# Vision tower layer with a top-2 expert FFN on one core: weight units moved within the expert loop, and the front and the router put in another order

## The chip, the cores and the metric

One core of one Trainium2 chip runs the whole layer in a single launch. The metric is device time in microseconds (us). Before the change it was 357.76 us, the median of 3 runs (357.52 to 359.44).

## What is computed

The reference takes 8 images of 3 x 64 x 64 and gives 8 x 257 rows of 192 values:

1. **Tokens.** Patches of 1, 2 and 4 pixels are gathered in Hilbert order, projected to 64 values for each level, the two coarse levels are interpolated to 256 positions, and the three are fused by a 192 x 192 matrix. A class row goes in front.
2. **Convolution.** After a layer norm each of the 192 channels is convolved with a kernel of its own, built from 64 complex exponentials. The kernel program does it as a transform, a product and an inverse transform. The result is added to the rows.
3. **Experts.** After a second layer norm each row goes to the 2 best of 8 experts by its logits; each expert is 192 to 768, gelu, 768 to 192, weighted by the row's gates. The result is added to the rows.

## The kernel before

Every engine has one hand-written list of instructions, and semaphores tie the lists together. Nothing is scheduled by a planner: an engine works through its list in order, and a wait holds all that stands behind it. SyncE (SP) issues nearly all direct DMAs, POOL the indirect ones.

**Front.** POOL gathers patches: 2 for the coarse level, 8 for the middle one, and 16 for each half of the positions of the fine level (L581). PE transposes and projects the coarse level (`y2_ps`) and the middle one (`t1_ps`, `y1_ps`), then fuses both into PSUM (`z_ps`). ACT regroups the fine patches by image (`by_image`, L698), PE turns them (`turn_level0`, L1345), ACT copies them back (`turned`, L705), and `fused` multiplies (PE L1381) and copies to h (ACT L728), half by half. The convolution's kernel runs beside it: ACT makes sines (`xsines`) and 32 envelopes (`xenvelopes`, L656), DVE multiplies them in four parts (`part_done`, L929), PE makes K (L1374), DVE spreads it to kd (L992), PE regroups it (L1401) and transforms it into khat (L1407 to 1413). Between these PE takes 18 pieces of the weights (`bounds`, L1311) for the trace product that fixes the fp16 scales (`squares`, L1416).

**Transforms.** For four pairs of images, PE transforms u, DVE multiplies with khat (`products`), PE transforms back, DVE adds to h and takes statistics (`second_stats`, L1092), POOL takes the root.

**Router.** For each pair ACT normalizes (`second_norm`, L790), PE turns x (`turn_x`) and multiplies it with the gate weights (`logit_strips`), ACT copies the strips (`strips`, L817), PE turns them back (`logits_back`), DVE copies the logits (`pair_logits`, L1109). The 257th rows, one for each image, follow on their own. Then DVE picks the two experts, counts, and builds the index of 40 blocks of 128 rows (L1179 to 1252), nearly alone.

**Loop.** For 40 blocks POOL gathers rows from `x_rows` in HBM (L612), PE turns them (`turn_rows`), multiplies up (`up`, L1559), turns the hidden values (`turn_hidden`, L1582) and multiplies down (L1569, L1574); ACT does gelu and a scaled fp16 copy hh (L854, L857), DVE the fp16 rest hl (`hidden`, L1279) and the gated output (L1272), POOL adds the rows to `out` (L621).

**Weights of the loop.** Each expert has three units: two of w_fc and one of w_proj, 24 in all. A unit is loaded in f32, ACT writes its fp16 high half (`high_parts`, L773), DVE the low half (`low_parts`, L1051), which counts up `piece_low`. `READY_UNITS` is 9: units 0 to 8 are converted before the loop, and `UNIT_SLOTS` gives blocks 1 to 7 the rest, two or three a block, ahead of that block's other work on ACT and DVE. The units share buffers: expert 3 takes those of expert 1, and so on (`UNIT_ROOM`), so a load waits for the low half of the unit that had the buffer before. This is on SP (L521 to 558), cut to what matters:

```
for n in range(3 * e, 3 * e + 3):
    before = [m for m in range(e) if UNIT_ROOM[m] == UNIT_ROOM[e]]
    if before:
        sp.wait_ge(piece_low, 3 * before[-1] + n % 3 + 1)
...
unit_loads_of(3)
sp.wait_ge(h2_ready, B)
...
sp.wait_ge(gates_ready, 1)
...
```

For units 9, 10 and 11 the wait is for 4, 5 and 6 low halves. Behind `unit_loads_of(3)` in SP's list stand the three stores of h to `out` (L547, L548), the three stores of the normalized rows and gates to `x_rows` (L553, L554), and the loads for experts 4 to 7. POOL's first gather of the loop waits for the index, and for all three stores of `x_rows` (`x_out`, L627).

Of the kernel before, what the change touches and what calls it, by code (L numbers as in the profile page):

```python
# [34 lines left out]
P = 128  # L35
B, CH, IMG = 8, 3, 64
D = 192
# [32 lines left out]
READY_UNITS = 9  # L70
UNIT_SLOTS = {i: (7 + 2 * i, 8 + 2 * i) for i in range(1, 7)} | {7: (21, 22, 23)}
# [107 lines left out]
def vit_layer(nc, t, out):  # L179

    with ExitStack() as ctx:
# [3 lines left out]
        def sem(name):  # L185
            return ctx.enter_context(nc.semaphore(name))
# [249 lines left out]
        xt_ps, xt_sb, logit_ps = sem("xt_ps"), sem("xt_sb"), sem("logit_ps")  # L436
        strip_ps, strip_sb, lg_ready = sem("strip_ps"), sem("strip_sb"), sem("lg_ready")
# [202 lines left out]
        def _(act):  # L640
# [33 lines left out]
            def level12_patches():  # L674
# [4 lines left out]
                act.wait_ge(t1_ps, 1)  # L679
                nc.scalar.activation(t1.rearrange("p b s -> p (b s)"), pf[0:96, 2048:3072], ACT.Copy).then_inc(t1_sb, 1)  # L680

            def level12():
# [4 lines left out]
                nc.scalar.activation(y2t[:, :, F0:], ps[0:EMB, 3, 0:B * 16].rearrange("p (b s) -> p b s", b=B),  # L687
                                     ACT.Identity, bias=tb[:, 1:2]).then_inc(y2_sb, 1)
                act.wait_ge(y1_ps, 1)
                nc.scalar.activation(y1t.rearrange("p b s -> p (b s)"), ps[0:EMB, 6, 0:512],  # L690
                                     ACT.Identity, bias=tb[:, 0:1]).then_inc(y1_sb, 1)
# [26 lines left out]
            def khat_inputs():  # L718

                act.wait_ge(kt_ps, 1)  # L720
                nc.scalar.activation(kt_sb.rearrange("p g b c -> p (g b c)"), ps[:, 6, 0:2 * D],
                                     ACT.Copy).then_inc(kt_ready, 1)
                act.wait_ge(khat_ps, 1)
                nc.scalar.activation(khat[:, :, :].rearrange("p (x y) d -> p x (y d)", x=2), ps[:, 4:6, 0:2 * D], ACT.Copy)
                nc.scalar.activation(k0[:, :, :].rearrange("p k d -> p (k d)"), ps[0:B, 6, 0:2 * D],
                                     ACT.Copy).then_inc(khat_ready, 1)

            def fused(half):  # L728

                for c in range(4):  # L730
                    act.wait_ge(h_ps, 4 * half + c + 1)
                    ins = nc.scalar.activation(h[:, half, 2 * c:2 * c + 2, :].rearrange("p b d -> p (b d)"),
                                               ps[:, 4 * half + c, 0:2 * D], ACT.Copy)
# [17 lines left out]
            level12_patches()  # L751
            xsines(0)
            xsines(1)
            xsines(2)
            xsines(3)
            level12()
            xenvelopes()
            level12_fused()
            by_image(0)
            turned(0, 0, B)  # L760
            fused(0)
            khat_inputs()
# [80 lines left out]
            act.wait_ge(xt_ps, B // 2 + 1)  # L843
            nc.scalar.activation(xt_last[:, 0], ps[:, 6, 0:B], ACT.Copy)
            nc.scalar.activation(xt_last[0:D2, 1], ps[0:D2, 7, 0:B], ACT.Copy).then_inc(xt_sb, 1)
# [20 lines left out]
        def _(dve):  # L866
# [110 lines left out]
            dve.wait_ge(zs_ps, 1)  # L977
            v.tensor_copy(z_shared[ROW0:P, :], ps[ROW0:P, 6, 0:D]).then_inc(zs_sb, 1)
# [3 lines left out]
            part_done(3)  # L982
            dve.wait_ge(zs_sb, 1)
# [26 lines left out]
            own.inc(v.tensor_copy(ident16[:, :], ident))  # L1010

# [142 lines left out]
            low_parts(3, 4)  # L1154
# [5 lines left out]
            low_parts(5)  # L1160
# [5 lines left out]


            own.inc(v.tensor_copy(ltri16[:, :], C["ltri"]))
            own.inc(v.memset(ones16[:, :], 1.0))
            own.inc(v.memset(ohb16[:, TILES], 0.0))  # L1170
# [112 lines left out]
            low_parts(6, 7, 8)  # L1283
            turned(0, 0)
            gates(0)
            turned(1, 1)
            gates(1)
            hidden(0)
            for i in range(1, NBLK):
                low_parts(*UNIT_SLOTS.get(i, ()))  # L1290
                if i + 1 < NBLK:
                    turned(i + 1, (i + 1) % 2)
                    gates(i + 1)
                output(i - 1)
                hidden(i)
# [4 lines left out]
        def _(pe):  # L1300
# [23 lines left out]
            pe.wait_ge(byb1_ready, 1)  # L1324
            for b in range(B):
                k = 2048 + b * P
                ins = nc.tensor.transpose(pf[0:96, k:k + P], byb1[:, b].rearrange("p g c -> p (g c)"), ident)
            ins.then_inc(t1_ps, 1)
# [6 lines left out]
            ins.then_inc(y2_ps, 1)  # L1335
            for n in range(4, 7):
                bounds(n)
# [43 lines left out]
            def fused(half):  # L1381

                for c in range(4):
                    if half:
                        pe.wait_ge(t0_sb, 2 + c)
                    for m in range(2):
                        at = P * half
                        ins = mm(ps[:, 4 * half + c, m * D:(m + 1) * D], lhsT=tok[:, 2 * c + m, at:at + P],
                                 rhs=zt[:, 2 * c + m, :], start=True, stop=True)
# [13 lines left out]
            ins.then_inc(kt_ps, 1)  # L1403

# [9 lines left out]

            pe.wait_ge(trace_ready, 1)
# [15 lines left out]
            def transform(c):  # L1431

                pe.wait_ge(u_ready, c + 1)
                for f in range(2):
                    if c:
                        pe.wait_ge(prod_ready, 2 * c + f - 1)
                    for k in range(2):
# [79 lines left out]
            logit_strips(2)  # L1517
            logits_back(2)
            turn_x(3)
            logit_strips(3)  # L1520
            logits_back(3)
            pe.wait_ge(xlast_ready, 1)
            pe.wait_ge(lg_ready, B // 2)
            nc.tensor.transpose(ps[:, 6, 0:B], x_last[:, 0:P], ident[0:B, 0:B])
            nc.tensor.transpose(ps[0:D2, 7, 0:B], x_last[:, P:D], ident[0:B, 0:B]).then_inc(xt_ps, 1)
            pe.wait_ge(xt_sb, B // 2 + 1)
            mm(ps[0:B, 7, 0:NE], lhsT=xt_last[:, 0], rhs=wga[:, 0:NE], start=True, stop=False)
            mm(ps[0:B, 7, 0:NE], lhsT=xt_last[0:D2, 1], rhs=wgb[:, 0:NE], start=False, stop=True).then_inc(logit_ps, 1)
# [132 lines left out]
```

## Time and profile before

| | |
|---|---|
| median of 3 runs | 357.76 us (357.52 to 359.44) |
| the profiled execution | 357.56 us, span 355.7 us |
| mean granted TensorE clock | 0.89 |
| busy share of the span | PE 76%, DVE 65%, POOL 53%, ACT 48% |

The span is what the trace covers; 1.9 us lie around it. Busy shares are means over stages that are bound by different engines, so the rows further down are taken from single stretches. A row of a timeline gives start and duration in us, engine, source line, what is written and read, the number of instructions, and in brackets how long the engine stood idle before it and what ended that.

### The profile page before, as it was taken

How to read it: one execution, taken by the hardware profiler on the slowest of the kernel's cores; microseconds unless marked ns; L12 is line 12 of the kernel's file. 1: busy time of each engine (PE TensorE's matmuls, PEld its weight loads, DVE VectorE, ACT ScalarE, POOL GpSimd, SP SyncE). 2: the span in 40 equal slices, each digit the busy share in tenths (PEclk: the TensorE clock that was granted, in tenths of full speed). 3: DMA queues.
4: the chain of work that ended last, by engine and by line, in shares of the span. 5: the costliest groups of instructions: out<-in, count | busy, mean ns of one | idle time of the engine just before them, and what ended most of it. 6: DMA issues, size and time to landing. Idle time of an engine off the chain costs nothing.

```text
span 355.7 us, 7094 instructions
## 1 busy us (share of the span) xinstructions
PE 272.1 (76%) x2334; PEld 205.9 (58%) x2334; DVE 232.5 (65%) x535; ACT 171.8 (48%) x269; POOL 188.2 (53%) x151
## 2 busy tenths in 40 slices
PE   0523983978999997312278988999999999999960
PEld 0412943856555654112156766878887888788840
DVE  4999977245799987699649896445544554455430
ACT  5957676325450387510057784444444444444430
POOL 3888788760201333500607765667665766666431
PEclk9975585999999999555599999999999999999996
DMA  4993190830605223756447512333242333231300
GB/s 127 309 292 134 19 348 12 276 100 2 155 1 157 68 87 90 217 179 191 110 149 200 138 26 36 48 51 50 32 56 45 47 41 53 41 50 18 32 2 0
DMA packets 22815, 35.46 MB, mean 100 GB/s; under 512 B 5350, under 2 KB 16092, under 8 KB 22782
## 3 DMA queue, kind: packets, MB, share of 16 engines
q1 hardware_dynamic: 13406, 26.77, 24.5%
q0 software_dynamic: 9088, 7.65, 14.3%
q10 hardware_dynamic: 288, 0.59, 0.5%
q8 instruction: 22, 0.36, 0.4%
q14 instruction: 11, 0.09, 0.1%
HBM read 29.40 MB, written 7.16 MB: 103 GB/s over the span
## 4 chain that ended last, share of the span: by engine, by line
PE 64%; DVE 17%; ACT 9%; DMA 5%; issue 3%; POOL 0%; POOLq 0%; DVEq 0%; SPq 0%
PE ps L1559 18%; PE ps L1574 10%; PE ps L1582 7%; PE ps L1481 6%; PE ps L1569 5%; PE ps L1440 4%; ACT wroom L659 2%; DMA stage<-w_proj 2%; DVE wroom L1056 2%; PE ps L1333 2%; PE ps L1551 2%; ACT wroom L670 2%; PE ps L1350 2%; PE ps L1318 1%; DVE sroom L1231 1%
## 5 line engine op out<-in xcount | busy, mean ns | idle before, releaser
L621 POOL DMA_INDIRECT out<-sroom,idx x40 | 63.4, 1586 | 55.8 <-DVE sroom L1272 33.9
L1559 PE MATMUL ps<-wroom,sroom 128*128 x400 | 72.9, 330 | 5.8 <-DVE sroom L1257 3.4
L1279 DVE SCALAR_TENSOR_TENSOR sroom<-ps,wsc,sroom 128x768 f16<-128x768 f32 x40 | 40.7, 1018 | 41.6 <-ACT sroom L857 41.6
L612 POOL DMA_INDIRECT sroom<-x_rows,idx x40 | 46.5, 1163 | 34.4 <-DVE idx L1248 22.5
L857 ACT ACTIVATE sroom<-ps,wsc 128x768 f16<-128x768 f32 x40 | 36.0, 900 | 54.5 <-PE ps L1582 54.5
L854 ACT ACTIVATE sroom<-ps,wsc 128x768 f32<-128x768 f32 x40 | 35.9, 898 | 48.8 <-PE ps L1559 48.8
L1559 PEld LDWEIGHTS ps<-wroom,sroom 128*128 128x128 f16 x400 | 38.5, 99 | 29.9 <-issue 9.3
L581 POOL DMA_INDIRECT sroom<-px,id_sb x32 | 43.2, 1349 | 9.8 <-issue 9.8
L1574 PE MATMUL ps<-wroom,sroom 128*128 x480 | 46.5, 247 | 0.2 <-DVE sroom L1279 0.2
L1574 PEld LDWEIGHTS ps<-wroom,sroom 128*128 128x128 f16 x480 | 37.5, 98 | 3.1 <-issue 0.5
L588 POOL TENSOR_TENSOR rstd<-veps,mhalf 128x2 f32<-128x2 f32 (+3 forms) x11 | 9.7, 882 | 51.2 <-DVE veps L972 51.0
L1272 DVE TENSOR_SCALAR sroom<-ps,gate 128x192 f32<-128x192 f32 x40 | 16.7, 418 | 29.8 <-PE ps L1574 28.4
L1582 PE MATMUL ps<-cst,sroom 128*128 128x128 f32 x240 | 33.0, 274 | 1.4 <-ACT sroom L854 1.4
L1582 PEld LDWEIGHTS ps<-cst,sroom 128*128 128x128 f32 x240 | 26.3, 141 | 2.2 <-ACT sroom L854 2.1
L1569 PE MATMUL ps<-wroom,sroom 128*128 x240 | 26.6, 246 | 1.1 <-ACT sroom L857 1.1
L1440 PE MATMUL ps<-uroom,fwd_sb 128*128 128x384 f32 x64 | 21.5, 489 | 0.8 <-DVE sroom L1086 0.8
L1481 PE MATMUL ps<-sroom,inv_sb 128*128 128x384 f32 x64 | 21.5, 488 | 0.0
L1569 PEld LDWEIGHTS ps<-wroom,sroom 128*128 128x128 f16 x240 | 19.5, 98 | 1.6 <-issue 1.3
L1440 PEld LDWEIGHTS ps<-uroom,fwd_sb 128*128 128x128 f32 x64 | 12.0, 190 | 9.7 <-DVE sroom L1086 1.4
L1551 PE MATMUL ps<-ident,sroom 128*128 128x128 f16 x120 | 13.4, 221 | 5.3 <-DMA sroom<-x_rows,idx 5.3
L1257 DVE COPY sroom<-ps 128x384 f16<-128x384 f16 x40 | 13.9, 348 | 4.5 <-PE ps L1551 4.5
L1481 PEld LDWEIGHTS ps<-sroom,inv_sb 128*128 128x128 f32 x64 | 11.9, 190 | 8.1 <-issue 0.7
(272 smaller groups left out, 451.2 us busy)
## 6 DMA issues: line engine op xcount, KB each, us to landing
stage<-w_fc SPq DMA_DIRECT2D x5, 512.0 KB, 5.4
stage<-w_proj SPq DMA_DIRECT2D x5, 512.0 KB, 5.9
stage<-w_proj SPq DMA_DIRECT2D x4, 576.0 KB, 4.9
uroom<-w_fc SPq DMA_DIRECT2D x4, 512.0 KB, 8.5
uroom<-w_proj SPq DMA_DIRECT2D x4, 512.0 KB, 4.4
x_rows<-sroom SPq DMA_DIRECT2D x2, 800.0 KB
sroom<-w_fc SPq DMA_DIRECT2D x4, 384.0 KB, 3.3
sroom<-w_fc SPq DMA_DIRECT2D x8, 192.0 KB, 4.4
```

The costliest lines, as they stand in the source:

```text
L581: nc.gpsimd.indirect_dma_start(raw0[:, half, g * B * 3:(g + 1) * B * 3], None, t["px0"], bass.IndirectOffsetOnAxis(ap=id0[:, half * GP + g ...
L612: nc.gpsimd.indirect_dma_start(xs[:, r, :], None, x_rows, bass.IndirectOffsetOnAxis(ap=idx[:, i:i + 1].bitcast(U32), axis=0), bounds_check ...
L621: nc.gpsimd.indirect_dma_start(out_rows, bass.IndirectOffsetOnAxis(ap=idx[:, i:i + 1].bitcast(U32), axis=0), o_sb[:, i % O_RING, :], None, ...
L854: nc.scalar.activation(hs[:, par].rearrange("p (k n) -> p k n", k=2), ps[:, 0:2, 0:H // 2], ACT.Gelu_apprx_tanh, scale=fc_back).then_inc(h ...
L857: nc.scalar.activation(hh[:, par].rearrange("p (k n) -> p k n", k=2), ps[:, 2:4, 0:H // 2], ACT.Copy, scale=h_scale).then_inc(hh_ready, 1)
L1279: v.scalar_tensor_tensor(out=hl[:, par].rearrange("p (k n) -> p k n", k=2), in0=ps[:, 2:4, 0:H // 2], scalar=h_scale, in1=hh[:, par].rearr ...
L1440: ins = mm(ps[:, 2 * f + k, 0:2 * D], lhsT=fwd[:, m, kt * P:(kt + 1) * P], rhs=u[:, m, 2 * c:2 * c + 2, :], start=m == 0, stop=m == 1)
L1481: ins = mm(ps[:, y_bank(c) + lt, 0:2 * D], lhsT=inv[:, kt, lt * P:(lt + 1) * P], rhs=yhat[:, kt, 2 * c:2 * c + 2, :], start=kt == 0, stop= ...
L1559: ins = mm(ps[:, half, 0:H // 2], lhsT=x3[:, par, x * P:(x + 1) * P], rhs=fc16[:, bass.ds(e * H + (w * N_FC + half * (H // 2)), H // 2)], ...
L1569: mm(ps[:, 5 + par, 0:D], lhsT=hh[:, par, k * P:(k + 1) * P], rhs=pj16[:, bass.ds(e * HT * D + (N_PJ + k * D), D)], start=k == 0, stop=False)
L1574: ins = mm(ps[:, 5 + par, 0:D], lhsT=hidden[:, par, k * P:(k + 1) * P], rhs=pj16[:, bass.ds(e * HT * D + k * D, D)], start=False, stop=k = ...
L1582: ins = nc.tensor.transpose(ps[:, 2 + k // 3, (k % 3) * P:(k % 3 + 1) * P], hs[:, par, k * P:(k + 1) * P], ident)
```

## The change

All is order, apart from the banks of PSUM in the second `fused` and in the last rows' logits, and one new semaphore `last_logit_ps`. SP's and POOL's lists stay as they are.

- ACT, PE, front: PE does the coarse level ahead of t1's transposes. ACT does the sines, the copies for the coarse level and t1, then the envelopes, then y1, `by_image(0)`, the zt copy, the copy of K, `turned(0)`, `fused(0)`, and the khat copies behind it.
- PE makes K right behind z, and `turn_level0(0)` and `fused(0)` come after K's regroup. `fused(1)` uses banks 0 to 3 and no longer waits for khat or the scales.
- DVE takes `part_done` ahead of the z_shared copy, and makes three small routing constants early.
- Router: ACT's `second_norm(3)` comes ahead of `strips(2)`; the last rows' transposes and logits come ahead of strips and `logits_back(3)`. Low halves 3 and 4 move from ahead of `second_stats(3)` to behind `pair_logits(2)`, low half 5 from there to behind the routing.
- Loop: 11 units instead of 9 are converted ahead of it; the others go two a block, one behind gelu (ACT) or ahead of `hidden` (DVE), one behind hh (ACT) or ahead of `output` (DVE).

```
-READY_UNITS = 9
-UNIT_SLOTS = {i: (7 + 2 * i, 8 + 2 * i) for i in range(1, 7)} | {7: (21, 22, 23)}
+READY_UNITS = 11
+def units_beside(i):
+    first = READY_UNITS + 2 * i
+    return [n for n in (first, first + 1) if n < UNITS]
...
-            level12_patches()
-            xsines(0)
...
-            level12()
+            level1_patches()
+            for k in range(4):
+                xsines(k)
+            level2()
             xenvelopes()
+            level1()
+            by_image(0)
             level12_fused()
-            by_image(0)
+            khat_inputs()
             turned(0, 0, B)
             fused(0)
-            khat_inputs()
+            khat_copies()
             by_image(1)
...
             x_turned(2)
+            second_norm(3)
             strips(2)
-            second_norm(3)
             x_turned(3)
+            act.wait_ge(xt_ps, B // 2 + 1)
+            nc.scalar.activation(xt_last[:, 0], ps[:, 2, 0:B], ACT.Copy)
+            nc.scalar.activation(xt_last[0:D2, 1], ps[0:D2, 3, 0:B], ACT.Copy).then_inc(xt_sb, 1)
+            x_high(B // 2)
             strips(3)
-            high_parts(6, 7)
-            x_high(B // 2)
...
-            high_parts(8)
+            high_parts(*range(6, 9))
...
             nc.scalar.activation(rs[:, 5], rs[:, 4], ACT.Exp).then_inc(gexp_ready, 1)
+            high_parts(9, 10)
...
                                      ACT.Gelu_apprx_tanh, scale=fc_back).then_inc(hs_ready, 1)
+                high_parts(*units_beside(i)[0:1])
                 act.wait_ge(ht_ps, i + 1)
...
+                high_parts(*units_beside(i)[1:2])
...
-                high_parts(*UNIT_SLOTS.get(i, ()))
                 gelu(i, i % 2)
...
-            dve.wait_ge(zs_ps, 1)
-            v.tensor_copy(z_shared[ROW0:P, :], ps[ROW0:P, 6, 0:D]).then_inc(zs_sb, 1)
             part_done(0)
             part_done(1)
             part_done(2)
             part_done(3)
+            dve.wait_ge(zs_ps, 1)
+            v.tensor_copy(z_shared[ROW0:P, :], ps[ROW0:P, 6, 0:D]).then_inc(zs_sb, 1)
...
             mean_times_root(2, n2, norm_ready)
-            low_parts(3, 4)
             n3 = second_stats(3)
...
             pair_logits(2)
-            low_parts(5)
+            low_parts(3, 4)
...
+            dve.wait_ge(last_logit_ps, 1)
+            own.inc(v.tensor_copy(lg[0:B, 2 * B], ps[0:B, 2, P:P + NE]))
             pair_logits(3)
-            own.sync()
-            dve.wait_ge(logit_ps, B // 2 + 1)
-            own.inc(v.tensor_copy(lg[0:B, 2 * B], ps[0:B, 7, 0:NE]))
...
-            low_parts(6, 7, 8)
+            low_parts(5, 6, 7)
             turned(0, 0)
             gates(0)
+            low_parts(8, 9, 10)
             turned(1, 1)
             gates(1)
             hidden(0)
+            low_parts(*units_beside(0)[0:1])
             for i in range(1, NBLK):
-                low_parts(*UNIT_SLOTS.get(i, ()))
...
+                low_parts(*units_beside(i - 1)[1:2])
                 output(i - 1)
+                low_parts(*units_beside(i)[0:1])
                 hidden(i)
...
-            turn_level0(0)
-
-            for n in range(10, 14):
-                bounds(n)
             pe.wait_ge(ytab_ready, 1)
             pe.wait_ge(xtab_ready, 4)
-            pe.wait_ge(t0_sb, 1)
             pe.wait_ge(zs_sb, 1)
...
-            pe.wait_ge(z_sb, 2)
-            pe.wait_ge(edge_zero, 3)
-            fused(0)
-            for n in range(14, 2 * BOUND_PIECES):
+            for n in range(10, 13):
                 bounds(n)
...
             ins.then_inc(kt_ps, 1)
+            turn_level0(0)
+            for n in range(13, 15):
+                bounds(n)
+            pe.wait_ge(t0_sb, 1)
+            pe.wait_ge(z_sb, 2)
+            pe.wait_ge(edge_zero, 3)
+            fused(0)
...
+            for n in range(15, 2 * BOUND_PIECES):
+                bounds(n)
             pe.wait_ge(trace_ready, 1)
...
             turn_level0(1)
+            fused(1)
             pe.wait_ge(khat_ready, 1)
-            pe.wait_ge(scale_ready, 1)
-            fused(1)
 
             pe.wait_ge(last_ready, 1)
-            pe.wait_ge(h_sb, 5)
...
```

## Rows read from the trace of the kernel before

**Rows 1.** Chain that ended last: shares of the span by engine; one piece (start, us).

```profile
PE 64%; DVE 17%; ACT 9%; DMA 5%; issue 3%; POOL 0%; POOLq 0%; DVEq 0%; SPq 0%
...
64.70 7.92 DMA stage<-w_proj
```

**Rows 2.** Timeline of ACT in the front.

```profile
48.98 8.21 ACT L659 ACTIVATE wroom<-sroom 128x192 f32<-128x192 f32 x32
57.09 1.42 ACT L695 ACTIVATE sroom<-ps 64x1536 f32<-64x1536 f32 x1
```

**Rows 3.** Timeline of DVE in the front.

```profile
51.14 1.76 DVE L932 TENSOR_TENSOR wroom<-wroom 128x1536 f32<-128x1536 f32 x1 [1.85 <-ACT wroom L659]
...
67.49 0.62 DVE L992 TENSOR_SCALAR wroom<-ps,cst 128x384 f32<-128x384 f32 x1 [6.73 <-PE ps L1376]
...
79.79 0.16 DVE L1062 COPY wsc<-ps 128x2 f32<-128x2 f32 x1 [3.46 <-PE ps L1416]
```

**Rows 4.** Timeline of POOL: the sixteenth and the thirty-second gather of fine patches.

```profile
51.82 1.90 POOL L581 DMA_INDIRECT sroom<-px,id_sb  x1 [0.30 <-issue]
...
75.08 0.94 POOL L581 DMA_INDIRECT sroom<-px,id_sb  x1 [0.30 <-issue]
```

**Rows 5.** Timeline of PE: both turn_level0; then 60 to 61 us (PEclk is last but two).

```profile
59.05 3.65 PE L1350 MATMUL ps<-cst,hroom 128*48 128x128 f32 x16 [7.41 <-ACT hroom L701]
...
81.27 1.92 PE L1350 MATMUL ps<-cst,hroom 128*48 128x128 f32 x16 [1.52 <-ACT hroom L701]
...
60.00:61.00 1.00, 1.00 (x6) 0.95 (x5) 0.77 (x1) 0.00 (x0) 0.90 (x1) 0.50 0.13 12
```

**Rows 6.** Timeline of DVE from the router to the loop.

```profile
131.69 2.92 DVE L1056 SCALAR_TENSOR_TENSOR wroom<-sroom,wsc,wroom 128x768 f16<-128x768 f32 x2
...
142.57 1.40 DVE L1056 SCALAR_TENSOR_TENSOR wroom<-stage,wsc,wroom 128x1152 f16<-128x1152 f32 x1
...
148.68 0.15 DVE L1174 COPY lg<-ps 8x8 f32<-8x8 f32 x1 [1.75 <-PE ps L1528]
...
171.55 3.27 DVE L1056 SCALAR_TENSOR_TENSOR wroom<-uroom,wsc,wroom 128x768 f16<-128x768 f32 x3
```

**Rows 7.** Timeline of SP's queue: issues, with the time that issuing took.

```profile
143.99 0.33 SPq L534 DMA_DIRECT2D stage<-w_proj  x1
144.42 1.04 SPq L547 DMA_DIRECT2D out<-hroom  x2
...
155.09 0.99 SPq L553 DMA_DIRECT2D x_rows<-sroom  x2
```

**Rows 8.** SP's waits: us in total, times, longest us.

```profile
SPq L534 <- DVE wroom L1056: 12.1, 4, 8.2
```

**Rows 9.** Windows of 2 us; the last two columns are DMA share and GB/s.

```profile
148.00:150.00 2.00, 0.34 (x4) 0.20 (x4) 1.12 (x5) 1.32 (x4) 0.68 (x2) 0.50 1.10 374
...
152.00:154.00 2.00, 0.63 (x7) 0.63 (x8) 1.79 (x8) 1.18 (x2) 0.00 (x0) 0.50 0.02 5
...
158.00:160.00 2.00, 0.00 (x0) 0.00 (x0) 1.93 (x5) 0.00 (x0) 0.00 (x0) 0.50 1.04 335
```

**Rows 10.** DVE's index and POOL's first gather; landing times of all of line L612.

```profile
170.31 0.18 DVE L1248 CAST idx<-idx_f 128x40 int32<-128x40 f32 x1
...
171.31 1.10 POOL L612 DMA_INDIRECT sroom<-x_rows,idx  x1 [22.49 <-DVE idx L1248]
...
DMA to landing us min/median/max: 2.2/2.7/6.3
```

**Rows 11.** Timeline of PE: up of blocks 1, 2, 3 and 8.

```profile
181.81 1.80 PE L1559 MATMUL ps<-wroom,sroom 128*128 x10 [0.73 <-issue]
...
186.18 1.80 PE L1559 MATMUL ps<-wroom,sroom 128*128 x10 [0.27 <-issue]
...
191.37 1.80 PE L1559 MATMUL ps<-wroom,sroom 128*128 x10 [0.83 <-DVE sroom L1257]
...
215.46 1.80 PE L1559 MATMUL ps<-wroom,sroom 128*128 x10 [0.53 <-DVE sroom L1257]
```

More of the change, by code:

```diff
@@ L436, in vit_layer @@
         xt_ps, xt_sb, logit_ps = sem("xt_ps"), sem("xt_sb"), sem("logit_ps")
+        last_logit_ps = sem("last_logit_ps")
         strip_ps, strip_sb, lg_ready = sem("strip_ps"), sem("strip_sb"), sem("lg_ready")
@@ L672, in xturns, with level1_patches @@
                 ins.then_inc(xturn_ready, 1)
-            def level12_patches():
+            def level1_patches():
                 act.wait_ge(raw1_in, 16 * 8)
@@ L678, in level12_patches, with level2 @@
                                      ACT.Copy).then_inc(byb1_ready, 1)
-                act.wait_ge(t1_ps, 1)
-                nc.scalar.activation(t1.rearrange("p b s -> p (b s)"), pf[0:96, 2048:3072], ACT.Copy).then_inc(t1_sb, 1)
-            def level12():
+            def level2():
                 act.wait_ge(tokw_in, 16 * TOKEN_LOADS)
@@ L688, in level12, with level1 @@
                                      ACT.Identity, bias=tb[:, 1:2]).then_inc(y2_sb, 1)
+                act.wait_ge(t1_ps, 1)
+                nc.scalar.activation(t1.rearrange("p b s -> p (b s)"), pf[0:96, 2048:3072], ACT.Copy).then_inc(t1_sb, 1)
+            def level1():
                 act.wait_ge(y1_ps, 1)
@@ L722, in khat_inputs, with khat_copies @@
                                      ACT.Copy).then_inc(kt_ready, 1)
+            def khat_copies():
                 act.wait_ge(khat_ps, 1)
@@ L732, in fused @@
                     ins = nc.scalar.activation(h[:, half, 2 * c:2 * c + 2, :].rearrange("p b d -> p (b d)"),
-                                               ps[:, 4 * half + c, 0:2 * D], ACT.Copy)
+                                               ps[:, c, 0:2 * D], ACT.Copy)
                     ins.then_inc(h_sb if half else h_copied, 1)
@@ L1010, in _ @@
             own.inc(v.tensor_copy(ident16[:, :], ident))
+            own.inc(v.tensor_copy(ltri16[:, :], C["ltri"]))
+            own.inc(v.memset(ones16[:, :], 1.0))
+            own.inc(v.memset(ohb16[:, TILES], 0.0))
             def first_stats(c):
@@ L1165, in _ @@
             own.inc(v.tensor_copy(ids16, C["ids"]))
-            own.inc(v.tensor_copy(ltri16[:, :], C["ltri"]))
-            own.inc(v.memset(ones16[:, :], 1.0))
-            own.inc(v.memset(ohb16[:, TILES], 0.0))
+            own.sync()
+            dve.wait_ge(last_logit_ps, 1)
+            own.inc(v.tensor_copy(lg[0:B, 2 * B], ps[0:B, 2, P:P + NE]))
             pair_logits(3)
-            own.sync()
-            dve.wait_ge(logit_ps, B // 2 + 1)
-            own.inc(v.tensor_copy(lg[0:B, 2 * B], ps[0:B, 7, 0:NE]))
             dve.wait_ge(lg_ready, B // 2)
@@ L1323, in _ @@
                 bounds(n)
[L1324 to L1328, printed above, removed]
             pe.wait_ge(tokw_in, 16 * TOKEN_LOADS)
@@ L1335, in _ @@
             ins.then_inc(y2_ps, 1)
+            pe.wait_ge(byb1_ready, 1)
+            for b in range(B):
+                k = 2048 + b * P
+                ins = nc.tensor.transpose(pf[0:96, k:k + P], byb1[:, b].rearrange("p g c -> p (g c)"), ident)
+            ins.then_inc(t1_ps, 1)
             for n in range(4, 7):
@@ L1387, in fused @@
                         at = P * half
-                        ins = mm(ps[:, 4 * half + c, m * D:(m + 1) * D], lhsT=tok[:, 2 * c + m, at:at + P],
+                        ins = mm(ps[:, c, m * D:(m + 1) * D], lhsT=tok[:, 2 * c + m, at:at + P],
                                  rhs=zt[:, 2 * c + m, :], start=True, stop=True)
                     ins.then_inc(h_ps, 1)
-            pe.wait_ge(z_sb, 2)
-            pe.wait_ge(edge_zero, 3)
-            fused(0)
-            for n in range(14, 2 * BOUND_PIECES):
+            for n in range(10, 13):
                 bounds(n)
@@ L1436, in transform @@
                         pe.wait_ge(prod_ready, 2 * c + f - 1)
+                    else:
+                        pe.wait_ge(h_sb, 6 + 2 * f)
                     for k in range(2):
@@ L1517, in _ @@
             logit_strips(2)
+            turn_x(3)
+            pe.wait_ge(xlast_ready, 1)
+            nc.tensor.transpose(ps[:, 2, 0:B], x_last[:, 0:P], ident[0:B, 0:B])
+            nc.tensor.transpose(ps[0:D2, 3, 0:B], x_last[:, P:D], ident[0:B, 0:B]).then_inc(xt_ps, 1)
             logits_back(2)
-            turn_x(3)
             logit_strips(3)
+            pe.wait_ge(xt_sb, B // 2 + 1)
+            mm(ps[0:B, 2, P:P + NE], lhsT=xt_last[:, 0], rhs=wga[:, 0:NE], start=True, stop=False)
+            mm(ps[0:B, 2, P:P + NE], lhsT=xt_last[0:D2, 1], rhs=wgb[:, 0:NE], start=False, stop=True).then_inc(last_logit_ps, 1)
             logits_back(3)
[L1522 to L1528, printed above, removed]
             pe.wait_ge(oh_ready, 1)
```

6 lines of the change are left out of this document (removed).

## The prediction

> **What bounds the kernel now.** I read the chain of work that ended last first, then each engine's timeline around the places that the diff edits, and the SP queue's own timeline last. Three stretches matter. The chain lies mostly on TensorE [rows 1], because the loop over 40 blocks is PE work back to back. Ahead of the loop it changes hands: in the front (0 to 89 us) ACT, PE and the patch gathers take turns; from 148.68 us DVE works alone through the routing; and then it is a DMA, the first gather of x_rows, on which the loop waits. In the loop a block starts every 4.5 us or so up to block 8, longer where DVE ends the wait [rows 11].
>
> What the reader should see before adding up anything is the SP queue. It issues in program order, and between 143.99 and 157 us it holds, one behind the other, the load of unit 11, three stores of the base rows to out, and three stores of x_rows. The load of unit 11 goes out at 143.99 [rows 7]. Low half 5 on DVE ends at 142.57 + 1.40 = 143.97 [rows 6]. That is no accident: unit 11 takes over unit 5's buffer, so SP waits there for the sixth low half, 8.2 us at the longest [rows 8]. Today nobody notices, since the stores go out long before POOL needs x_rows.
>
> **The change, part by part.**
>
> *Front.* The envelopes on ACT (8.21 us, starting at 48.98 [rows 2]) no longer stand behind t1's transposes and y1. PE does level 2 first, so ACT can start them after its four sines and two copies, about 7 us earlier. The four products on DVE then no longer wait: the first had 1.85 us of waiting [rows 3], the others a little each, so the tables are ready some 2.5 us sooner, less the 0.36 of the z_shared copy now behind them. The K product also no longer stands behind turn_level0(0). Against this, by_image(0) now stands ahead of the zt copy, and has to wait for the sixteenth patch gather: it is issued at 51.82 and ends at 53.7 today [rows 4], and will be about 1.5 us later because the DVE products that lengthen it come earlier. With landing that is some 57.5, then 1.42 for zt [rows 2] and 1.76 for DVE's sum, so that kd starts near 61.5 rather than 67.49 [rows 3].
>
> This gain of 6 us hardly reaches the second half. From kd to the second turn_level0 it takes 81.27 - 67.49 = 13.8 us today [rows 3, 5]. Off this come the wait for the last weight piece, whose load ended at 72.62 [rows 1], about 2.5 us behind kd, and some 2 us of copies on ACT that now run beside PE. Onto it come, between kd and that point, turn_level0(0) (1.92 us at 81.27, 3.65 at 59.05 [rows 5]), its copy (estimated at 1), the first fused product (estimated at 2.8, 1.92 x 192 / 128, the columns of its 16 matmuls), and three weight pieces with the trace product (estimated at 3). That is 18.0, and the start at 79.5 rather than 81.27. by_image(1) sets a floor: the last patch gather is issued at 75.08 and lasts 0.94 [rows 4], so the earliest start is 78.1 (a gain of 3.2). The other end is a loss of 1.5: PE waits twice for some 2 to 3 us between z and kd, and after the 7.41 us wait at 59.05 its granted clock was 0.50, the lower of its two levels [rows 5]. I take 1.5 us gained, near the sum, less part of one cold step. Dropping khat_ready, scale_ready and h_sb 5 from fused(1) frees nothing: PE's order is full there. The three memsets and casts of the routing (0.44 us) move beneath DVE's 3.46 us wait at 79.79 [rows 3]: nothing.
>
> *Router.* Low halves 3 and 4 took 2.92 us ahead of the last tiles' statistics [rows 6]; they now stand behind pair 2's logits. Low half 5, 1.40 us, leaves the stretch. The last row's logits stand ahead of strips(3), so DVE's 1.75 us wait at 148.68 goes [rows 6]. At most this is 1.75 + 1.40 = 3.15 us. Back in come the two low halves at 3.27 - 1.40 = 1.87 us (the same kinds at 171.55 [rows 6]), which gives 3.15 - 1.87 = 1.3; the earlier statistics add a little, since ACT's norm of tile 3 moves ahead of strips(2). I take 1.6, with ends of 0.5 and 3.15. Late next is DVE itself, with the two low halves and xs's memset.
>
> *What is queued behind the moved low half.* The change lets low_parts(5) run after start_ready, in front of 6 and 7. In the frame of before, that is 171.55 [rows 6]. SP is not touched: it sits at unit 11 until 171.55 + 1.40 = 172.95, with the base stores and the x_rows stores behind it, and POOL's first gather waits for x_out. From the end of low half 5 to the end of that traffic it took today from 143.97 to 152.0, where the DMA engines fall still [rows 9]: 8.0 us for unit 11 and the base rows. The x_rows stores then had to wait for the gates and went out at 155.09 [rows 7]; now they follow in the ring at once. They are 2 x 128 x 8 x 800 B and 8 x 800 B, 1.645 MB, and at the 335 GB/s of their own stretch today [rows 9] take 4.9 us. The gather comes 0.8 us after its release, as today from 170.49 to 171.31 [rows 10]. So it starts at 172.95 + 8.0 + 4.9 + 0.8 = 186.65 rather than 171.31: **+15.3 us**, from which the earlier gains come off, since they move DVE's whole chain.
>
> How far could those 12.9 us shrink? All seven transfers are 3.81 MB by their shapes. At the best rate of these windows, 374 GB/s [rows 9], they take 10.2 us, and some 0.5 from issue to the first byte: 2.2 less. The Trainium skill (DMA: Bandwidth & Descriptors, Anatomy of one DMA) states a fixed 2.0 us and then 436 GB/s; as an estimate by that page the seven would need 10.7 us, and the sum would be 2.2 us smaller. That rate is above every one of the windows, so the trace speaks against it; the 12.9 stand.
>
> *The first gather.* Gathers land in 2.2 to 6.3 us, 2.7 in the middle [rows 10]. Today the first one flies alone. After the change expert 4's unit loads are in the ring right behind x_rows and share the engines. Ends: 0 and 3.6; I take 2.0, past the middle since the traffic is certain.
>
> *Loop.* Units 9 and 10 are converted before it; 11 to 23 go two to a block, one half behind gelu and one behind the hh copy on ACT, and DVE's low halves are split in the same manner. A high half (about 0.9) fits after gelu while PE does turn_rows, down and turn_hidden. DVE's waits before an up go. What stays is PE's own 4.5 us a block up to block 8, a little over 186.18 - 181.81 = 4.4 [rows 11], with the register load in front of each up. Blocks 1 to 7 take 215.46 - 181.81 = 33.65 us now, and 7 x 4.5 = 31.3 then: 2.4 saved. Ends: 3.5 saved, or 2 lost if ACT's high half delays the hh copy.
>
> **Sum.** -1.5 (front) - 1.6 (router) + 15.3 (SP) + 2.0 (gather) - 2.4 (loop) = +11.8. The profiled execution took 357.56 us (span 355.7 and 1.9 around it), 0.2 below the median of 357.76. Forecast: 369.4 us.
>
> **Rivals.**
> 1. *The stores are not held* (faster). Place: SP's wait in front of unit 11. If it were met before the routing, only the gains count: 357.56 - 1.5 - 1.6 - 2.4 = 352.1 us. The point from which it decides: the sixth low half has to come before about 157, that is 14 us ahead of where DVE's program has it. For it speaks that ACT has high half 5 done early; against it the 0.02 us between low half 5 and the load [rows 6, 7], and that no other instruction raises the count. Chance 0.05.
> 2. *The ring moves faster*. The seven transfers at 374 GB/s throughout, 2.2 us less: 367.2 us. Against it, the stretch of x_rows stays at 335 [rows 9]. The Trainium skill's rule named above would give this time. Chance 0.12.
> 3. *The loop is starved as well*. Loads 17 to 23 wait for low halves that now begin only behind turned(0), and a high half in front of the hh copy holds hh, hl and down whenever its unit is late. At the 5.2 us of the blocks that DVE ended (191.37 - 186.18 [rows 11]) instead of 4.5, seven blocks cost 4.9 more: 374.5 us. Against it: SP issues loads 12 to 16 without a wait once the base rows have landed. Chance 0.13.
> 4. *Gains cancel the stall* (no change). They would have to reach 17 us where their upper ends, 3.2 + 3.15 + 3.5, come to 10. Chance 0.03.
>
> The forecast itself has 0.67. Its unknown terms reach from about -4 to +5 us around it, seldom all at once; the range is 364.0 to 374.0, which takes in rival 2 and most of the forecast's own, and leaves out rivals 1, 4 and half of 3. A measurement of this kernel tells about 0.5% (1.8 us) from no change. Faster: 0.05; within: 0.03; slower: 0.92.
>
> **What would show it.** In the changed kernel's profile: the SP load of unit 11 right behind a low half that runs after the routing, with the seven transfers in one unbroken stretch; POOL's first gather waiting some 12 to 15 us beyond the index; a second turn_level0 start near 79.8; the routing's first reduction about 3 us earlier; ups 4.5 us apart in blocks 1 to 7. A gather that follows the index within 1 us would prove the main step wrong, whatever the total.

## The result and the profile after

The kernel with the change takes 370.84 us, the median of 4 runs (369.80 to 372.15), against 358.06 us for the kernel before in the same series (357.52 to 359.44). The ratio is 1.035, 95% interval 1.031 to 1.040: slower by 12.8 us. The forecast was 369.4 us, within 364.0 to 374.0, and slower. The profiled execution took 370.56 us, span 368.8, so 13.0 more than the one of before (357.56).

The shares of the new chain come first, then the piece of it that tells what the loop waited for (start and duration, us; SPq is SP's queue of DMA issues):

```profile
PE 57%; POOL 15%; DVE 9%; DMA 7%; issue 6%; SPq 2%; ACT 1%; POOLq 0%; DVEq 0%
...
165.90 1.34 DVE wroom L1072
168.76 3.13 SPq L554
171.99 1.07 SPq L559
173.10 0.87 SPq L559
174.01 7.09 DMA x_rows<-sroom
181.99 7.75 DMA sroom<-x_rows,idx
```

SP's queue is on the path now [rows 1 had 0%], and the path runs through it as the prediction said: low half 5 (L1072), then the stores of `out` (L554), the stores of `x_rows` (L559), the gather. The timeline of DVE around the index shows where low half 5 went:

```profile
164.58 0.18 DVE L1258 CAST idx<-idx_f 128x40 int32<-128x40 f32 x1
...
165.81 1.41 DVE L1072 SCALAR_TENSOR_TENSOR wroom<-stage,wsc,wroom 128x1152 f16<-128x1152 f32 x1
167.14 1.94 DVE L1072 SCALAR_TENSOR_TENSOR wroom<-uroom,wsc,wroom 128x768 f16<-128x768 f32 x2
190.40 0.36 DVE L1267 COPY sroom<-ps 128x384 f16<-128x384 f16 x1 [21.31 <-PE ps L1563]
```

The index is 5.7 us earlier than before [rows 10], but low half 5 ends at 167.22, and DVE then stands idle for 21.31 us. SP's queue and its longest wait (last column) answer to [rows 7, 8]:

```profile
167.25 0.33 SPq L540 DMA_DIRECT2D stage<-w_proj  x1
167.68 1.04 SPq L553 DMA_DIRECT2D out<-hroom  x2
168.76 3.13 SPq L554 DMA_DIRECT2D out<-h_last  x1
171.99 1.98 SPq L559 DMA_DIRECT2D x_rows<-sroom  x2
174.01 2.59 SPq L560 DMA_DIRECT2D x_rows<-sroom  x1
176.73 1.10 SPq L535 DMA_DIRECT2D hroom<-w_fc  x1
```
```profile
SPq L540 <- DVE wroom L1072: 41.7, 5, 24.5
```

The load of unit 11 goes out 0.03 us after low half 5, and six stores that have no use for it follow. The windows of that stretch (last two columns: DMA share, GB/s) are full from 170 on [rows 9]:

```profile
168.00:170.00 2.00, 0.00 (x0) 0.00 (x0) 1.08 (x2) 0.00 (x0) 0.00 (x0) 0.50 0.86 157
170.00:172.00 2.00, 0.00 (x0) 0.00 (x0) 0.00 (x0) 0.00 (x0) 0.00 (x0) 0.50 1.02 358
...
178.00:180.00 2.00, 0.00 (x0) 0.00 (x0) 0.00 (x0) 0.00 (x0) 0.00 (x0) 0.50 1.11 322
180.00:182.00 2.00, 0.00 (x0) 0.00 (x0) 0.00 (x0) 0.00 (x0) 0.01 (x1) 0.50 1.02 295
...
184.00:186.00 2.00, 0.00 (x0) 0.00 (x0) 0.00 (x0) 0.00 (x0) 1.39 (x2) 0.50 1.02 369
```

POOL's first gather, and PE's first transposes and ups of blocks 0, 1 and 8, answer to [rows 10, 11]:

```profile
181.99 1.10 POOL L618 DMA_INDIRECT sroom<-x_rows,idx  x1 [40.07 <-DMA x_rows<-sroom]
```
```profile
189.88 0.48 PE L1563 MATMUL ps<-ident,sroom 128*128 128x128 f16 x3 [26.54 <-DMA sroom<-x_rows,idx]
191.84 3.38 PE L1571 MATMUL ps<-wroom,sroom 128*128 x10 [1.48 <-issue]
...
197.79 1.80 PE L1571 MATMUL ps<-wroom,sroom 128*128 x10 [0.70 <-issue]
...
228.43 1.79 PE L1571 MATMUL ps<-wroom,sroom 128*128 x10
```

In the kernel before, the first transposes and the up of block 0 were:

```profile
174.33 0.48 PE L1551 MATMUL ps<-ident,sroom 128*128 128x128 f16 x3 [5.26 <-DMA sroom<-x_rows,idx]
176.13 3.08 PE L1559 MATMUL ps<-wroom,sroom 128*128 x10 [1.33 <-DVE sroom L1257]
```

The gather starts 10.7 us later than before and is in use 7.89 us after its start, where it was 3.02 before (171.31 to 174.33). From the up of block 1 to that of block 8 it is 30.64 us rather than 33.65. The front and the end of the router gained (PE, ACT's `by_image(1)`, POOL, then DVE; to [rows 4, 5, 6]):

```profile
77.25 0.38 PE L1429 MATMUL ps<-squares,cst 128*128 128x2 f32 x2 [0.97 <-DVE squares L1022]
77.77 1.92 PE L1363 MATMUL ps<-cst,hroom 128*48 128x128 f32 x16
```
```profile
77.04 0.59 ACT L710 ACTIVATE hroom<-sroom 128x384 f32<-128x384 f32 x1 [1.04 <-DMA sroom<-px,id_sb]
```
```profile
74.35 0.94 POOL L587 DMA_INDIRECT sroom<-px,id_sb  x1 [0.30 <-issue]
```
```profile
138.96 0.19 DVE L1128 COPY lg<-ps 128x32 f32<-128x32 f32 x1 [0.93 <-PE ps L1485]
139.06 2.58 DVE L1072 SCALAR_TENSOR_TENSOR wroom<-sroom,wsc,wroom 128x768 f16<-128x768 f32 x2
...
142.92 0.15 DVE L1183 COPY lg<-ps 8x8 f32<-8x8 f32 x1
...
143.20 0.30 DVE L1191 TENSOR_REDUCE rs<-lg 128x17 f32<-128x136 f32 x1
```

The row of before for the last of these is:

```profile
148.93 0.30 DVE L1181 TENSOR_REDUCE rs<-lg 128x17 f32<-128x136 f32 x1
```

The second `turn_level0` starts 3.5 us earlier. The first reduction starts 5.7 us earlier, of which 2.2 arise in the router, all of them behind pair 2's logits (138.96 to 143.20, before 142.47 to 148.93); the copy of the last rows' logits (L1183), which waited 1.75 us before [rows 6], waits no more.

### The profile page after: what moved, and what is told of

Read it like the earlier page. It is cut to its first block, busy times and chain, and to the rows that moved or that the text cites. A ratio compares the mean times of both kernels' runs of the same rounds, so it can differ in the third digit from the quotient of the medians.

```text
span 368.8 us, 7092 instructions
## 1 busy us (share of the span) xinstructions
PE 275.5 (75%) x2334; PEld 208.2 (56%) x2334; DVE 231.2 (63%) x535; ACT 172.5 (47%) x269; POOL 184.2 (50%) x151
## 3 DMA queue, kind: packets, MB, share of 16 engines
q0 software_dynamic: 9088, 7.65, 13.9%
## 4 chain that ended last, share of the span: by engine, by line
PE 57%; POOL 15%; DVE 9%; DMA 7%; issue 6%; SPq 2%; ACT 1%; POOLq 0%; DVEq 0%
PE ps L1571 18%; POOL sroom L587 11%; PE ps L1586 11%; PE ps L1594 7%; PE ps L1494 6%; PE ps L1581 5%; PE ps L1453 4%; POOL sroom L583 3%; DMA sroom<-x_rows,idx 2%; DMA x_rows<-sroom 2%; PE ps L1563 2%; DMA id_sb<-id 1%; DVE sroom L1241 1%; DVE wroom L1072 1%; SPq L554 1%
## 5 line engine op out<-in xcount | busy, mean ns | idle before, releaser
L627 POOL DMA_INDIRECT out<-sroom,idx x40 | 64.3, 1607 | 59.7 <-DVE sroom L1282 41.1
L618 POOL DMA_INDIRECT sroom<-x_rows,idx x40 | 44.2, 1105 | 52.0 <-DMA x_rows<-sroom 40.1
L587 POOL DMA_INDIRECT sroom<-px,id_sb x32 | 42.1, 1316 | 9.7 <-issue 9.7
L1563 PEld LDWEIGHTS ps<-ident,sroom 128*128 128x128 f16 x120 | 10.2, 100 | 31.9 <-issue 27.0
```

What stands on the lines that cost most here:

```text
L587: nc.gpsimd.indirect_dma_start(raw0[:, half, g * B * 3:(g + 1) * B * 3], None, t["px0"], bass.IndirectOffsetOnAxis(ap=id0[:, half * GP + g ...
L618: nc.gpsimd.indirect_dma_start(xs[:, r, :], None, x_rows, bass.IndirectOffsetOnAxis(ap=idx[:, i:i + 1].bitcast(U32), axis=0), bounds_check ...
L627: nc.gpsimd.indirect_dma_start(out_rows, bass.IndirectOffsetOnAxis(ap=idx[:, i:i + 1].bitcast(U32), axis=0), o_sb[:, i % O_RING, :], None, ...
```

## The experiments

The question was whether one moved low half really makes the whole loss, how large its pieces are, and what the rest of the change is worth without it. Each ratio is to the kernel before in the same series; its medians were 358.89 us (experiments 1 to 4), 358.55 (5 and 6) and 358.98 (7 and 8).

**1. Low half 5 back ahead of the routing** (the changed kernel otherwise).

```
-            low_parts(3, 4)
+            low_parts(3, 4, 5)
...
-            low_parts(5, 6, 7)
+            low_parts(6, 7)
```

> The changed kernel with low half 5 moved back to the router, right behind low halves 3 and 4, and all else as changed. Theory (SP's list holds the base stores and the x_rows stores behind the load of unit 11, which waits for low half 5): unit 11's load goes out near 142 us, the first gather follows the index within 1 us, and with the front, the router and the loop keeping their gains the time falls to about 350.5 us. Rival A (the late low half costs by its place on DVE, not through SP): about 369 to 371 us. Rival B (the unit loads of experts 4 and 5 crowd the stores and gathers wherever they stand): 355 to 358 us.

Measured: 350.66 us (4 runs, 350.13 to 351.43), ratio to before 0.978 (0.975 to 0.981). POOL's first gather:

```profile
166.64 1.10 POOL L618 DMA_INDIRECT sroom<-x_rows,idx  x1 [25.17 <-DVE idx L1258]
```

It waits for the index again (165.64 + 0.18), and PE uses its rows 2.95 us after its start. One argument in each of two calls turns 12.8 us of loss into some 8 us of gain.

**2. Low half 5 left where the change puts it, but SP's list changed**, so that nothing stands behind the load of unit 11 that the gather needs.

```
-            unit_loads_of(3)
+            unit_loads_of(3, (0, 1))
...
-            for e in range(4, NE):
+            unit_loads_of(4)
+            unit_loads_of(3, (2,))
+            for e in range(5, NE):
                 unit_loads_of(e)
```

> The changed kernel with one edit on SP alone: the load of unit 11 stands behind the three x_rows stores and the loads of expert 4, while low half 5 stays behind the routing. Theory (order of SP's list): 349 to 351 us, first gather within 1 us of the index. Rival A (place of low half 5 on DVE): still about 370 us. Rival B (crowding): 355 to 358 us.

Measured: 349.02 us (348.72 to 349.88, 4 runs), ratio 0.974 (0.971 to 0.976). From SP's queue, and POOL's first gather:

```profile
142.89 1.34 SPq L553 DMA_DIRECT2D out<-hroom  x2
...
149.37 0.99 SPq L559 DMA_DIRECT2D x_rows<-sroom  x2
...
167.28 0.33 SPq L540 DMA_DIRECT2D stage<-w_proj  x1
```
```profile
165.60 1.10 POOL L620 DMA_INDIRECT sroom<-x_rows,idx  x1 [23.67 <-DVE idx L1260]
```

Unit 11's load still goes out at 167.28, and it costs nothing there. So it is not the late low half nor the late load that cost, but the stores queued behind the load's wait. This version beats both kernels, by 9.9 us the one before.

**3. The kernel before with that one move** (low half 5 behind the routing, nothing else).

```
-            low_parts(5)
...
-            low_parts(6, 7, 8)
+            low_parts(5, 6, 7, 8)
```

> The kernel before with one edit: low half 5 behind the routing, in front of low halves 6 to 8; front, router and loop as before. Theory: the first gather starts some 14.8 us behind low half 5's end (about 187.7 us instead of 171.3) and lands late, so 374 to 379 us. Rival A without SP: low half 5's own 1.4 us, so 357 to 359 us.

Measured: 379.75 us (379.69 to 380.95, 4 runs), ratio 1.060 (1.057 to 1.063), a little above what was expected. Low half 5 ends at 173.18, and then POOL and PE show:

```profile
188.05 1.10 POOL L612 DMA_INDIRECT sroom<-x_rows,idx  x1 [39.02 <-DMA x_rows<-sroom]
```
```profile
196.13 0.48 PE L1550 MATMUL ps<-ident,sroom 128*128 128x128 f16 x3 [26.84 <-DMA sroom<-x_rows,idx]
```

14.87 us from low half 5's end to the gather, and 8.08 from its start to its use: the same two pieces as in the changed kernel (14.77 and 7.89), so both belong to the move and not to its company.

**4. The first gather without company.** In the changed kernel SP waits for that gather's landing before it issues the loads of experts 4 to 7.

```
+            sp.wait_ge(xs_in[0], 16)
             for e in range(4, NE):
                 unit_loads_of(e)
```

> The changed kernel, with SP waiting for the first gather to land before it issues the unit loads of experts 4 to 7. If the late landing of the first gather (7.9 us from its start to PE's first transpose, against 3.0 before) is the unit loads' doing: 3.0 us again, and 366 to 367 us in all if the loop does not starve for unit 12. Rival (it lands late because x_rows was just written, or for POOL's sake): still 7 to 8 us, and 370 to 372 us or more.

Measured: 366.10 us (365.01 to 367.29, 4 runs), ratio 1.020 (1.016 to 1.024), 4.7 us less than the changed kernel by the medians of two series, 4.1 between the profiled executions. From POOL, PE, and windows of half a microsecond ahead of the gather (DMA share and GB/s last):

```profile
181.96 1.10 POOL L619 DMA_INDIRECT sroom<-x_rows,idx  x1 [40.01 <-DMA x_rows<-sroom]
```
```profile
184.82 0.48 PE L1564 MATMUL ps<-ident,sroom 128*128 128x128 f16 x3 [21.45 <-DMA sroom<-x_rows,idx]
```
```profile
179.50:180.00 0.50, 0.00 (x0) 0.00 (x0) 0.00 (x0) 0.00 (x0) 0.00 (x0) 0.50 1.07 309
180.00:180.50 0.50, 0.00 (x0) 0.00 (x0) 0.00 (x0) 0.00 (x0) 0.00 (x0) 0.50 0.20 53
180.50:181.00 0.50, 0.00 (x0) 0.00 (x0) 0.00 (x0) 0.00 (x0) 0.00 (x0) 0.50 0.00 0
```

Now 2.86 us from start to use: the 4.9 us that the changed kernel's landing had more are the unit loads beside it. The first up is 5.1 us earlier; 0.86 of that goes into a later wait for a gather (at 208.16). The gather itself starts no earlier, so the loads do not lengthen the wait for x_rows. The windows tell what ends that wait: the bytes stop near 180.2, and the gather starts 1.8 us later.

**5. The front alone** (the kernel before with the front's edits of ACT, PE and DVE, but for the three small constants, which are part of experiment 7).

```
+            by_image(0)
             level12_fused()
-            by_image(0)
+            khat_inputs()
             turned(0, 0, B)
             fused(0)
-            khat_inputs()
+            khat_copies()
...
-            turn_level0(0)
...
             ins.then_inc(kt_ps, 1)
+            turn_level0(0)
```

> The kernel before with the edits of the front alone (ACT's order, PE's order, z_shared behind the products, banks of the second fused product); router, low halves and loop as before. If the front's gain seen in the changed kernel's trace (second turn_level0 at 77.77 instead of 81.27) is worth its size at the end: 3.5 us less than before, 354.2 us. Rival (the router or DVE's low halves take it up): 356 to 358 us.

Measured: 354.74 us (353.42 to 355.54, 6 runs), ratio 0.989 (0.986 to 0.992). PE's second `turn_level0`:

```profile
78.07 1.92 PE L1356 MATMUL ps<-cst,hroom 128*48 128x128 f32 x16 [0.24 <-ACT hroom L704]
```

The first transform starts at 85.74 rather than 88.94, the routing's first reduction at 145.34 rather than 148.93: the front's gain reaches the router whole. It reaches the first up of the loop too (172.45 rather than 176.13); in the profiled execution 1.2 us of it then go in block 1, whose up took 3.02 us, not 1.80, as the granted clock was 0.50 up to 180 (see the last section).

**6. The loop alone** (the kernel before with `units_beside` in place of `UNIT_SLOTS`, 11 units converted ahead, low half 5 in the router).

```
-READY_UNITS = 9
+READY_UNITS = 11
...
+                high_parts(*units_beside(i)[0:1])
                 act.wait_ge(ht_ps, i + 1)
...
+                low_parts(*units_beside(i - 1)[1:2])
                 output(i - 1)
+                low_parts(*units_beside(i)[0:1])
                 hidden(i)
```

> The kernel before with the loop's edits alone: 11 units ready, one high half behind gelu and one behind hh, low halves split; low half 5 stays in the router, so SP is not held. If the blocks 1 to 7 shrink as in the changed kernel's trace (30.6 instead of 33.7 us): about 3 us less, 354.8 us. Rival (two low halves ahead of block 1 and a high half in front of hh give it back): 357 to 359 us.

Measured: 355.78 us (354.96 to 357.30, 8 runs), ratio 0.993 (0.990 to 0.995). From block 1's up (183.10) to block 8's (213.75) it is 30.65 us, as in the changed kernel. The loop's gain does not need the rest of the change.

**7. The router alone** (the kernel before with the last rows' logits early, `second_norm(3)` ahead of `strips(2)`, the three small constants early, and low halves 3 to 5 together behind pair 2's logits).

```
+            second_norm(3)
             strips(2)
-            second_norm(3)
...
-            low_parts(3, 4)
...
-            low_parts(5)
+            low_parts(3, 4, 5)
...
+            dve.wait_ge(last_logit_ps, 1)
+            own.inc(v.tensor_copy(lg[0:B, 2 * B], ps[0:B, 2, P:P + NE]))
             pair_logits(3)
```

> The kernel before with the router's part of the change alone (last rows' logits ahead of strips, low halves 3 to 5 together behind pair 2's logits, the three small constants early); low half 5 stays ahead of the routing, so SP is not held. In the changed kernel the first reduction came 2.2 us earlier than its front explains, and putting low half 5 back ahead of the routing made the index 1.06 us later. Theory (DVE bounds the end of the router): the reduction comes 2.2 - 1.06 = 1.1 us earlier than 148.93, at 147.8, and the time falls by as much, to about 357.2, with the first gather within 1 us of the index. Rival (the last rows' logits alone decide, the low halves are free): the reduction comes 1.75 us or more earlier, 147.2 or sooner, and the time is 356.5 or less.

Measured: 358.26 us (355.98 to 359.16, 12 runs), ratio 0.997 (0.995 to 0.999). DVE's end of the router:

```profile
142.61 0.19 DVE L1115 COPY lg<-ps 128x32 f32<-128x32 f32 x1 [1.08 <-PE ps L1469]
142.72 2.41 DVE L1059 SCALAR_TENSOR_TENSOR wroom<-sroom,wsc,wroom 128x768 f16<-128x768 f32 x2
145.05 1.57 DVE L1059 SCALAR_TENSOR_TENSOR wroom<-stage,wsc,wroom 128x1152 f16<-128x1152 f32 x1
...
148.19 0.30 DVE L1178 TENSOR_REDUCE rs<-lg 128x17 f32<-128x136 f32 x1
```

The reduction is 0.74 us earlier (1.1 expected), the time by its medians 0.7. DVE has no wait for another engine in front of it, and PE's last logits end at 145.19, 3.0 us ahead of it. The rival (1.75 or more) fell: DVE's own work bounds this place, and so the reordering is worth 0.74 us; the other 1.5 of the changed kernel's 2.2 are low half 5's absence. Experiment 1 agrees: with low half 5 back it takes 5.70 us from pair 2's logits (138.56) to the reduction (144.26), 1.5 more than the 4.24 of the changed kernel. The 1.06 of the expectation compared two executions in which pair 2's logits lay 0.40 us apart.

**8. Still more low halves behind the routing.** If DVE bounds the router's end, low halves 3 and 4 should go as well. This is experiment 2 with them behind the routing, all loads of expert 3 behind the `x_rows` stores, and units 9 to 23 in the loop.

```
-READY_UNITS = 11
+READY_UNITS = 9
...
-            high_parts(9, 10)
...
-            low_parts(3, 4)
...
-            low_parts(5, 6, 7)
+            low_parts(3, 4, 5)
...
-            low_parts(8, 9, 10)
+            low_parts(6, 7, 8)
```

> The fast order (stores ahead of unit 11's load) taken further: low halves 3 and 4 go behind the routing as well, all three loads of expert 3 behind the x_rows stores, and high halves 9 and 10 into the loop, two units a block from unit 9 on. Theory (DVE's low halves bound the end of the router): DVE has the first reduction as soon as PE's last logits, which end at 141.5 there, so 1.0 to 1.5 us earlier than 143.2; the first gather follows the index by about 1 us; the loop has four more half units on ACT and five low halves more on DVE and gives back up to 1.5. Time 347.5 to 350.5 beside 349.0 for the fast order. Rival (the loads of expert 3, now in the ring beside the first gather, crowd it as those of experts 4 and 5 did): the first gather lands 5 us or more after its start rather than 2.9, and the time is 351 or more.

Measured: 350.67 us (349.72 to 351.18, 6 runs), ratio 0.976 (0.973 to 0.979), against 0.974 (0.971 to 0.976) for experiment 2: no gain, and a little above the 347.5 to 350.5 expected. The start of the loop is as hoped, and is then lost (PE):

```profile
167.07 0.48 PE L1562 MATMUL ps<-ident,sroom 128*128 128x128 f16 x3 [5.10 <-DMA sroom<-x_rows,idx]
169.03 3.38 PE L1570 MATMUL ps<-wroom,sroom 128*128 x10 [1.48 <-issue]
...
174.97 3.21 PE L1570 MATMUL ps<-wroom,sroom 128*128 x10
...
209.00 1.80 PE L1570 MATMUL ps<-wroom,sroom 128*128 x10 [2.02 <-DVE wroom L1072]
```

The routing's first reduction, at 141.83, is 1.4 us earlier than in the changed kernel, and the first up 1.46 earlier than in experiment 2 (170.49). The rival fell for the first gather: it starts at 164.21 and is in use 2.86 us later, though the first load of expert 3 goes out 1.27 us behind it. The second gather (165.61), 0.13 us behind that load, landed only after 7.1 us, of which PE waited 0.33. What eats the gain is the loop: block 1's up takes 3.21 us, not 1.80, and block 8, in front of which PE waits for all 24 units, waits 2.02 us for a low half, as two more units are converted in the loop and the last low half ends at 208.2. The part of block 1 may belong to this execution rather than to the kernel: it comes from the granted clock (last section), and the profiled run is one of three with a mean clock of 0.886 (350.92 to 351.18 us), where the other three, with 0.891 to 0.896, took 349.72 to 350.43.

## Why the prediction was right, and which terms were off

The main step held in place and in kind: unit 11's load right behind low half 5, the seven transfers in one full stretch, ups about 4.4 us apart, and a gather that starts 14.8 us behind low half 5. (Beyond the index it is 17.2 us; the 12 to 15 named for that among the signs did not fit the forecast's own sum, which had 16.2.) Experiments 1 to 3 show it from three sides: without the moved low half no stall, without the stores behind the wait no stall, and with the move alone the whole stall. The sum came out 1.2 us low of the profiled execution's +13.0, because errors of both signs met: the gains were 2.9 us larger than forecast and the losses 4.0. That the sum lies nearer than its largest terms is luck. The terms, as forecast and as the two traces give them:

| term | forecast | measured | from |
|---|---|---|---|
| front | -1.5 | -3.5 | second turn_level0, 81.27 to 77.77 |
| router | -1.6 | -2.2 | first reduction, 148.93 to 143.20, less 3.5 |
| SP | +15.3 | +16.4 | first gather, 171.31 to 181.99, with 5.7 added back |
| first gather | +2.0 | +4.9 | start to first transposes, 3.02 before, 7.89 after |
| loop | -2.4 | -2.7 | first up to block 8, 39.33 to 36.59 |
| sum | +11.8 | +12.9 | |

*SP.* The transfers were sized right: 12.9 us forecast from low half 5's end to the end of the traffic, 13.0 measured (167.22 to 180.2 in experiment 4, where nothing follows). What was short is the last 0.8, taken from the index's release of the gather; the release by a store took 1.8 us here from the last bytes. Rival 2 fell with it. The Trainium skill (DMA: Bandwidth & Descriptors, Anatomy of one DMA — SWDGE (gpsimd) path) states 2.0 us plus the bytes at 436 GB/s for one DMA that GpSimd issues; put to SP's seven transfers as if they were one, as the prediction did, it gives an estimated 10.7 us. The chain above has 13.9, from 167.25 to 174.01 + 7.09 = 181.10, at 322 to 373 GB/s in the full windows.

*First gather.* This is the term that failed most against its own bounds: 4.9 us, past its end of 3.6. The step that was too small is the price of a gather behind unit loads. The 2.0 was set between the middle landing of the trace of before (2.7 us) and the slowest (6.3), but that slowest one is the third gather (174.66), behind the loads of two units of expert 5 (172.58, 173.51), and the gathers beside it took 6.0 and 5.4; in the changed kernel five units stand ahead of the first gather. Nor did the first gather of before fly quite alone: a unit load went out 1.27 us behind it, and it was in use after 3.02 us all the same. Experiment 4 shows the cause: with the loads held back, 2.86 us.

*Front.* Forecast 1.5, and 3.2 as the upper end; measured 3.5. The start of kd came out (61.5 forecast, 61.07 measured), partly by luck: the path that was summed, from the gather over zt to DVE's sum, was through at 60.17, and kd then waited 0.90 us for PE's K (L1384), which was not in the sum. The step from kd to the second `turn_level0`, summed to 18.0 us, was too long: PE was through its weight pieces at 76.28, 15.2 us behind kd, though the first `turn_level0` took 1.95 us, near the value used. What then set the start is the floor that was named, `by_image(1)` behind the last gather: it ends at 77.63 (77.04 + 0.59), and the chain runs through it. PE's trace product, which waited 0.97 us for DVE, ends at the same time and so is as near a bound; in experiment 5, where it ends 0.1 us ahead of `by_image(1)`, PE's last wait is for `by_image(1)`. The last gather started 0.73 us earlier than assumed (74.35 for 75.08), as the prediction took its time for fixed, but from its start to PE it took 3.4 us and not 3.0, so that the floor lay 0.3 us below its 78.1. Experiment 5 prices the whole front at 3.8 us by its medians.

*Router.* Forecast 1.6, measured 2.2, and DVE was the bound. Out of its stretch behind pair 2's logits went low half 5 (1.40), the waits in front of the last pair's (0.77) and the last rows' logits (1.75), the small constants (0.44), and 0.47 of a cast that took 0.17 us rather than 0.64; in came low halves 3 and 4. The prediction had not counted the 0.77, and it had set the constants at nothing, by looking at the place they went to and not at the place they left. The two low halves took 2.58 us, not 1.87. The earlier statistics, which were to add a little, added nothing: pair 2's logits moved by the front's 3.5 us and no more.

*Loop.* Right, 0.3 short: blocks 1 to 7 saved 3.0 us, and block 0 took 0.3 longer (5.95 for 5.68 from its up to the next). Rival 3 (starved by late units; its 374.5 should read 374.3, 369.4 + 4.9) fell: no up of blocks 1 to 8 waits for DVE. Experiment 8 shows the same loop starved with two more units in it.

Without the stall the change would have been a gain: by the terms above 3.5 + 2.2 + 2.7 = 8.4 us. The parts on their own gave 3.8, 0.7 and 2.8 us by their medians; with the 1.5 of low half 5's absence that is 8.8. Experiment 2, which keeps them all, gave 9.9, by its interval 8.6 to 10.5, and 8.7 between the profiled executions.

## What to carry to other kernels

When a step that counts up a semaphore is moved later, look up every queue that waits for that count and list what stands behind the wait: here a 1.4 us conversion held six stores and, through them, the whole loop. Put transfers that nothing holds ahead of one that waits for a recycled buffer; on SP's list that alone was worth 22 us (370.84 to 349.02). And a wait that disappears is worth only what the next one behind it allows, so price an operation at the place it leaves as well as at the place it goes to.

## What was unexpected of the hardware

- **A gather behind large loads.** POOL's gather of 128 rows was in use 7.9 us after its start where the loads of expert 4 and of two units of expert 5 had gone out ahead of it, and 2.9 us after it where none were. Where a load was issued 1.27 us behind the gather (experiment 8) it was again 2.9, but the next gather, 0.13 us behind that one load, took 7.1 us to land. So in these runs a lead of 1.3 us over the first load was enough, and a gather with one load just ahead of it and more behind took nearly as long as one behind five units; what each load adds was not tried.
- **The end of a store.** Between the last bytes of x_rows (180.2) and the gather they release (181.96) lie 1.8 us with no traffic; by the chain the store ends at 174.05 + 7.01 = 181.06, so that 0.9 us of it are the store's own end and 0.9 the start on POOL. The index released the gather 0.8 us after its cast ended (experiments 1, 2, 7 and 8).
- **TensorE's clock at the start of the loop.** After 5 us without work on PE, the clock rose from its lower level (1.2 GHz) in two kernels at different times: in experiment 2, with the first up at 170.49, the window from 172 to 174 us has 0.70 and the next 1.00; in experiment 8, with the first up at 169.03, the windows up to 176 have 0.50, that from 176 to 178 has 0.53. PE was busy for 3.28 of the 4 us from 170 to 174 in the first and for 3.51 in the second. Block 1's up took 1.4 us longer for it. Experiment 5 has the late rise too, with the first up at 172.45 and 0.50 up to 180, though its loop is that of the kernel before, where the first up came at 176.13 and the window from 178 to 180 has 0.81. So the lists of the loop do not decide it alone. What made the difference was not tried and stays open.
